# Key and value products of one batch as three products of rounded halves

**Profile.** How to read it: one execution, slowest core, us unless ns; L and a number is a source line. 1 busy time by engine, 2 the same in 40 slices (tenths; PEclk the granted TensorE clock), 3 DMA queues, 4 the chain that set the end, 5 groups by cost and what they waited for, 6 DMA issues and landing times.

```text
span 197.0 us, 3054 instructions
## 1 busy us (share of the span) xinstructions
PE 184.5 (94%) x1014; PEld 129.1 (66%) x1014; DVE 152.5 (77%) x368; ACT 112.6 (57%) x198; POOL 68.4 (35%) x96
## 2 busy tenths in 40 slices
PE   7789969989898998999999999999999998999994
PEld 2345538944443897898448898898988446874393
DVE  1898887988859979899446999475867996877943
ACT  3258768757597234468456352437865776667500
POOL 3778964261167210610545110545005810041000
PEclk9999999999999999999999999999999999999999
DMA  5999940000000000000000000000000000011003
GB/s 162 295 247 222 391 182 0 2 0 3 0 0 2 2 3 0 0 0 0 0 3 0 0 0 3 2 0 2 3 0 0 0 0 0 3 40 68 0 3 107
DMA packets 4351, 8.59 MB, mean 44 GB/s; under 512 B 496, under 2 KB 2672, under 8 KB 4080
## 3 DMA queue, kind: packets, MB, share of 16 engines
q1 hardware_dynamic: 3328, 6.16, 8.5%
q0 software_dynamic: 720, 2.16, 5.6%
q10 hardware_dynamic: 288, 0.08, 0.2%
HBM read 9.51 MB, written 1.05 MB: 54 GB/s over the span
## 4 chain that ended last, share of the span: by engine, by line
PE 71%; DVE 8%; issue 5%; ACT 2%; DVEq 0%
PE bank L1313 18%; PE bank L1386 11%; PE bank L1371 10%; PE bank L1443 9%; PE bank L1326 8%; PE bank L1357 5%; PE bank L1409 4%; PE bank L1397 4%; PE bank L1280 3%; DVE inner L918 2%; DVE mixed L918 2%; ACT sig_bf L623 1%; ACT hT L567 1%; DVE delta L959 1%; DVE e_inv L962 1%
## 5 line engine op out<-in xcount | busy, mean ns | idle before, releaser
L1326 PE MATMUL bank<-actT_bf,expert_gu 128*128 128x512 bf16 x176 | 42.6, 380 | 2.1 <-DVE inner L918 0.9
L623 ACT ACTIVATE sig_bf<-bank 128x512 bf16<-128x512 f32 x44 | 26.0, 597 | 16.3 <-PE bank L1326 14.3
L1326 PEld LDWEIGHTS bank<-actT_bf,expert_gu 128*128 128x128 bf16 x176 | 15.7, 98 | 24.9 <-DVE inner L918 3.8
L372 POOL TENSOR_TENSOR rstd<-var_eps,minus_half 128x2 f32<-128x2 f32 x16 | 11.6, 724 | 21.9 <-DVE var_eps L842 19.3
L1443 PE MATMUL bank<-val_hi,silu_hi 128*128 128x256 f32 x64 | 18.4, 288 | 0.0
L1443 PE MATMUL bank<-val_hi,silu_lo 128*128 128x256 f32 x64 | 18.1, 283 | 0.0
L1443 PE MATMUL bank<-val_lo,silu_hi 128*128 128x256 f32 x64 | 18.1, 283 | 0.0
L918 DVE TENSOR_TENSOR inner<-sig_bf,bank 128x512 bf16<-128x512 bf16 x22 | 14.7, 684 | 2.5 <-ACT sig_bf L623 1.9
L1037 DVE TENSOR_TENSOR inner<-inner,bank 128x512 f32<-128x512 f32 x16 | 10.4, 684 | 6.9 <-ACT inner L689 6.9
L918 DVE TENSOR_TENSOR mixed<-sig_bf,bank 128x512 bf16<-128x512 bf16 x22 | 14.7, 681 | 1.3 <-ACT sig_bf L623 1.2
L689 ACT ACTIVATE inner<-bank 128x512 f32<-128x512 f32 x16 | 9.0, 599 | 10.2 <-PE bank L1313 8.6
(11 more groups left out here) (130 smaller groups left out, 439.7 us busy)
## 6 DMA issues: line engine op xcount, KB each, us to landing
expert_gu<-in_expert_gu POOLq DMA_DIRECT2D x3, 384.0 KB, 5.3
X<-in_key SPq DMA_DIRECT2D x1, 1024.0 KB, 6.6
val_stage<-in_val SPq DMA_DIRECT2D x1, 1024.0 KB, 9.4
result<-X SPq DMA_DIRECT2D x3, 256.0 KB, 2.2
expert_down<-in_expert_down POOLq DMA_DIRECT2D x1, 704.0 KB, 7.3
X<-in_x SPq DMA_DIRECT2D x2, 256.0 KB, 3.8
X<-in_x SPq DMA_DIRECT2D x1, 512.0 KB, 8.4
kv_w<-in_rkv SPq DMA_DIRECT2D x1, 512.0 KB, 3.5
```

Of the source, the lines that this page charges most:

```text
L372: g.tensor_tensor(rstd[:, q, 0, tiles], var_eps[:, q, 0, tiles], minus_half[:, tiles], ALU.pow).then_inc(rstd_ready, 1)
L623: a(sig_bf[:, n % 2, :], ring_bank(n, 0)[:, :], ACT.Sigmoid).then_inc(act_read_ring, 1)
L1326: last = mm(ring_bank(n, side)[:, :], expert_gu[:, c, side, k, :], actT_bf[:, j % 2, k, :], start=(k == 0), stop=(k == KH - 1))
```

**Old kernel.**

| what | us |
|---|---|
| median of 3 runs | 198.44 (198.3 to 198.62) |
| the profiled execution's own time | 198.79 |
| its span | 197.0 |
| TensorE busy | 184.5 (94%) |
| VectorE busy | 152.5 (77%) |
| ScalarE busy | 112.6 (57%) |
| GpSimd busy | 68.4 (35%) |
| ScalarE rounding of 128x512 from SBUF (`silu_hi`), two in a row | 1.24 |
| VectorE remainder of 128x512 (`silu_lo`), two in a row | 1.29 |
| GpSimd remainder of 128x512 (`val_lo`), two in a row | 2.48 |
| ScalarE idle from the sigmoid at 62.56 to that at 67.67 | 4.51 |

**Computes.**

```python
h = _layer_norm(x, ln1_g, ln1_b)
hh = _time_shift(h)                              # one token back
k = (h * tm_mk + hh * (1 - tm_mk)) @ Wk.T        # 512x256 by 256x256
v = (h * tm_mv + hh * (1 - tm_mv)) @ Wv.T
r = (h * tm_mr + hh * (1 - tm_mr)) @ Wr.T
wkv = _wkv_run(k, v, tm_first, tm_decay)
x = x + jax.nn.sigmoid(r) * wkv @ Wo.T
```

**Change tried.** For batch 1, `rkv(1, 1)` and `rkv(2, 1)` become `kv_split(1)` and `kv_split(2)`. ScalarE rounds the key and value weights to fp32r once and GpSimd makes their remainder; ScalarE rounds the mixed inputs and VectorE makes their remainders. The halves of the weights lie in the batch 1 parts of `actT_hi` and `actT_lo`, those of the inputs in the slots of `silu_hi` and `silu_lo`. Batch 0 and both receptances stay as they were.

```diff
+        kv_w_hi, kv_w_lo = (w[:, 1].rearrange("p k s -> p (k s)") for w in (actT_hi, actT_lo))
+        kv_hi, kv_lo = ([w[:, KH * n:KH * (n + 1), :] for n in range(2)] for w in (silu_hi, silu_lo))
...
 # GpSimd
+            def split_kv_weights():
+                pool.wait_ge(kv_w_hi_ready, 1)
+                g.tensor_tensor(kv_w_lo, kv_w[:].rearrange("p w k m -> p (w k m)"), kv_w_hi.bitcast(f32),
+                                ALU.subtract).then_inc(kv_w_lo_ready, 1)
...
             split_key_weights(2)
+            split_kv_weights()
             inv_std(3)
...
 # ScalarE
+            def round_kv_weights():
+                act.wait_ge(kv_loaded, 16)
+                a(kv_w_hi, kv_w[:].rearrange("p w k m -> p (w k m)"), ACT.Copy).then_inc(kv_w_hi_ready, 1)
+
+            def round_mixed(w):
+                act.wait_ge(val_step, 2)
+                for k in range(KH):
+                    act.wait_ge(mixed_ready, 3 * KH + KH * w + (KH if w == 2 else k + 1))
+                    a(kv_hi[w - 1][:, k, :], mixed[:, w, k, :], ACT.Copy).then_inc(kv_hi_ready, 1)
...
-            experts(1, 8, EC)
+            experts(1, 8, 10)
+            round_kv_weights()
+            expert(1, 10)
...
             keep_inner_norm(4)
-            r_sigmoid(1)
+            round_mixed(1)
+            r_sigmoid(1, [0])
+            round_mixed(2)
+            r_sigmoid(1, [1])
             load_exp_table(1)
...
 # VectorE
+            def split_mixed(w):
+                for k in range(KH):
+                    dve.wait_ge(kv_hi_ready, KH * (w - 1) + k + 1)
+                    v.tensor_tensor(kv_lo[w - 1][:, k, :], mixed[:, w, k, :], kv_hi[w - 1][:, k, :].bitcast(f32),
+                                    ALU.subtract).then_inc(kv_lo_ready, 1)
...
             mix(1, 2)
+            split_mixed(1)
+            split_mixed(2)
             key_part(1)
...
 # TensorE
+            def kv_split(w):
+                n = STEP["rkv"[w], 1, 0]
+                w_hi, w_lo = (x.rearrange("p (w k m) -> p w k m", w=2, k=KH)[:, w - 1] for x in (kv_w_hi, kv_w_lo))
+                pe.wait_ge(kv_w_lo_ready, 1)
+                pe.wait_ge(kv_hi_ready, KH * w)
+                for m in range(KH):
+                    ring_free(n, m)
+                    ms = slice(m * P, (m + 1) * P)
+                    for k in range(KH):
+                        mm(ring_bank(n, m)[:, :], w_hi[:, k, ms], kv_hi[w - 1][:, k, :], start=(k == 0), stop=False)
+                    for k in range(KH):
+                        mm(ring_bank(n, m)[:, :], w_lo[:, k, ms], kv_hi[w - 1][:, k, :], start=False, stop=False)
+                    for k in range(KH):
+                        if m == 0:
+                            pe.wait_ge(kv_lo_ready, KH * (w - 1) + k + 1)
+                        last = mm(ring_bank(n, m)[:, :], w_hi[:, k, ms], kv_lo[w - 1][:, k, :],
+                                  start=False, stop=(k == KH - 1))
+                    last.then_inc(ring_filled, 1)
...
-            for w in range(3):
-                rkv(w, 1)
+            rkv(0, 1)
+            kv_split(1)
+            kv_split(2)
             key(0, 2)
             project_out(1)
```

More of the change, by code:

```diff
@@ L285, in macaron_kernel @@
         rwkv_ready = sem("rwkv_ready")
+        kv_lo_ready = sem("kv_lo_ready")
         silu_lo_ready = sem("silu_lo_ready")
@@ L302, in macaron_kernel @@
         e2_ready = sem("e2_ready")
+        kv_w_hi_ready = sem("kv_w_hi_ready")
+        kv_hi_ready = sem("kv_hi_ready")
         key_in_hi_ready = sem("key_in_hi_ready")
@@ L320, in macaron_kernel @@
         val_lo_ready = sem("val_lo_ready")
+        kv_w_lo_ready = sem("kv_w_lo_ready")
         x12_ready = sem("x12_ready")
@@ L645, in round_shared, with r_sigmoid @@
                     a(shared_main_hi[j % 2], sig_f[:, s, :], ACT.Copy).then_inc(shared_inner_hi_ready, 1)
-            def r_sigmoid(b):
+            def round_kv_weights():
[6 more added lines that the diff above has]
+                    a(kv_hi[w - 1][:, k, :], mixed[:, w, k, :], ACT.Copy).then_inc(kv_hi_ready, 1)
+            def r_sigmoid(b, chunks=range(KH)):
                 n = STEP["r", b, 0]
@@ L650, in r_sigmoid @@
                     act.wait_ge(gain_ready, KH * b)
-                for k in range(KH):
+                for k in chunks:
                     filled(n, k)
```

**Estimate beforehand.** TensorE was taken to bound the kernel where the change acts, with the added work hidden: 198.44 - 1.5 + 0.1 for small new waits = 197.05 us, between 196.6 and 197.9, with a chance of 0.90 for faster.

**Outcome.** The edit saved 0.5% of the run time.

The changed kernel took 197.40 us as the median of 6 runs (196.96 to 197.91), the kernel before 198.35 (198.16 to 198.62): a ratio of 0.995, with a 95% interval of 0.9933 to 0.9967, so faster by 0.95 us, with an interval of 0.65 to 1.33: clear of the scatter, and half a per cent of the whole.

A forecast was written before the change was run, and what follows sets the result against it.

The forecast's parts named there:

- TensorE's own time: Batch 1 receptance, key, value: TensorE sets the end and gives up about 1.5 us.
- The size of that term: Batch 1 key and value: 16 native records, 7.05 us, become 24 rounded products, 5.50 us.
- VectorE and ScalarE would hide the rounding and the remainders: Ahead of key's bias and first sigmoid: four 0.65 us subtractions fit 2.93 us idle, two 0.62 us roundings fit 2.22.
- an overrun of GpSimd costs nothing: Before the inverse deviation at 67.49: 2.5 us remainder fills 2.74 us; result first used at 70.83, some tenths over are free.
- 0.1 us for small waits: In the sum for the whole kernel: 0.1 us added for small new waits.
- The way to a slower kernel that the prediction named: GpSimd's subtraction slows VectorE's expert-weight products at 64.5; four subtractions delay `rwkv`; 199.2 us; chance of slower 0.05.
- a microsecond in the norm: At 64.5, VectorE's expert-weight products slowed by GpSimd's subtraction: norm and transposes a microsecond late.
- 1.5 us more from the four remainders: Ahead of batch 1 key's bias: four VectorE subtractions make `rwkv` late by another 1.5 us.

The follow-up runs named there:

- that kernel: GpSimd's weight remainder doubled to 128x2048 in one instruction, against the changed kernel: 200.27 us, ratio 1.0084 to the kernel before the change.

**Why the prediction was right.**

It forecast 197.05 us, 1.4 us below the kernel before; the measured gain is 0.95 us (0.65 to 1.33), and 1.07 us (0.99 to 1.47) when timed again. The forecast gain lies just outside the first interval and inside the second. The direction and the cause were right. Three sizes were a little off, all to the same side.

**The main cause of the gain is TensorE's own time.** In batch 1 the key and value products leave 16 native fp32 records of 0.43 us, 6.87 us in one piece; the change puts 24 products of rounded (fp32r) operands of 0.233 us in their place, 5.60 us. From the receptance to the output projection the chain of waits goes from 13.31 to 12.06 us, and the rest of the kernel keeps that: from the projection to the last write it is 88.05 us before and 87.97 after. A kernel with only the products changed and nothing prepared had the same 12.06 us and took 197.13 us; one with everything prepared but native products had 13.31 us and took 198.39, against 198.26 for the kernel before.

**The size of that term failed by 0.28 us.** The prediction took 7.05 us for the native records, two thirds of a chain piece of 10.57 us that also held the receptance. That piece is not even: its first 8 records, the receptance, take 3.70 us and the other 16 only 6.87. The piece carries its start in these 8: the weight loads come every 0.43 us throughout, and 8 times that is 3.44. In a kernel with the same preparation but native products the 16 stood in a row of their own, 6.87 us. And the prediction took 5.50 us for 24 split products from the channel-mix key, while these took 5.60. So 1.55 us, rounded to 1.5 in the sum, became 1.27. With the three terms of each product in the order of the key's products the 24 still took 5.60 us; why these products are 0.1 us slower in all than the key's was not found.

**That VectorE and ScalarE would hide the rounding and the remainders was right.** Four remainders of 0.62 us went into VectorE's 2.93 us idle ahead of the key's bias, which still came 0.32 us earlier than before, the roundings delayed the second sigmoid by 0.05 us, and `rwkv` kept its lead on the projection, 0.84 us after and 0.82 before. With none of the preparation made, receptance to projection took the same 12.06 us.

**The step that failed in kind was that an overrun of GpSimd costs nothing.** The prediction looked only at who waits for GpSimd's result: its 2.5 us weight remainder would fill an idle of 2.74 us, and the inverse deviation behind it was not wanted for another 3 us. The subtraction took 3.09 us, and what it held up was not its own successor but VectorE: a 128x2 addition that runs 0.17 us when alone took 0.58 us and ended with the subtraction. Of these 0.41 us VectorE had about 0.2 in hand. The rest made the last expert outputs late, and TensorE's 22 down products of the experts, of which the last 14 need them, took 2.63 us in place of 2.42. That is the 0.19 us by which the chain is longer up to the norm's transposes (45.96 us, not 45.77). With the weight remainder left out the addition took 0.17 us and the stretch 45.78; with it twice as wide, 2.19 us longer, the addition became 2.21 us longer (2.79 us), and the kernel took 200.27 us, or 199.48 to 199.78 in the executions whose clock stayed full. The prediction allowed 0.1 us for small waits; this one is 0.19. Why the subtraction took 3.09 us and not 2.5 was not tried. It began at 64.51, while a VectorE product with two SBUF inputs ran until 65.38, and another GpSimd instruction of 128x1024 takes 2.37 us later in the same kernel, so that product is the likely cause. At 2.5 us the subtraction would by estimate have ended at 67.01, just ahead of the addition at 67.04, and would hardly have held it.

The way to a slower kernel that the prediction named began at the same place, GpSimd's long subtraction beside VectorE, and gave it a microsecond in the norm, and 1.5 us more from the four remainders. The first was five times too large and named another victim: VectorE's product with the expert weights took 1.05 us beside the subtraction, 1.04 before, and the small addition was held instead. The second did not come.

The Trainium skill, SBUF — State Buffer, section "SBUF: two separate sides", says that VectorE and GpSimd share one pair of ports as an exclusive lock: whichever starts first keeps it for its whole instruction, be it a GpSimd instruction or a VectorE instruction in a two-port mode or with two SBUF inputs (the latter only against a GpSimd instruction that reads SBUF), and the other is blocked. The runs agree in both directions, though no row names the mode of the addition, which has one SBUF input: the addition grew with the length of GpSimd's one instruction (0.17, 0.58, 2.79 us for none, 128x1024 and 128x2048), and GpSimd's two value remainders took 4.74 us beside VectorE's four two-input remainders (2.49 us) and 2.52 us without them. The norm's statistics, with one SBUF input as well, were not held beside the subtraction (0.75 and 0.30 us, as before).

Taken together the trace has -1.25 + 0.19 + 0.01 - 0.08 = -1.13 us, inside both measured intervals; the -0.08 from the projection to the last write is scatter. Differences of 0.2 us between two of these kernels were read from the trace; the times alone don't separate them, since the start of the first products alone moves by up to 0.5 us from one execution to the next.

**What to carry to other kernels.**

Price a replacement on TensorE by rows that hold nothing else: a mean over a piece of the chain that begins with other products hides its start, which was worth 0.18 us of 1.5 here. When work goes to an idle GpSimd, look at what VectorE does in the same microseconds and not only at who waits for the result: here one small addition from SBUF to SBUF was held until GpSimd's instruction ended, while an addition with one input from PSUM (0.69 us) and the norm's statistics were not. The cost grew with what was left of GpSimd's instruction; that a shorter one, or one placed where VectorE idles, costs less follows from that, but no run here moved it. Roundings and remainders cost nothing where the engines that make them had been idle, waiting for TensorE.

**What the runs showed of the hardware.**

- A native fp32 product of 128x512 leaves two records and takes 0.86 us (6.87 us for 8 products); three fp32r products that stand in for it take 0.70 us. Splitting wins about 18% of TensorE's time for that work (5.60 us for 6.87).
- A VectorE instruction held by GpSimd shows no idle time ahead of it: its duration grows (0.17 to 2.79 us). A duration that is long for its shape is the thing to look for.
- A GpSimd instruction is held as well: two remainders took 4.74 us beside VectorE's remainders in place of 2.52. It cost nothing here: `rwkv` was ready 0.84 us ahead of the output projection in either case.
- TensorE's granted clock fell to half, 1.2 GHz, in one profiled execution after TensorE had stood idle for 2.24 us. The 14 products behind the wait so cost 1.02 us more, and the stretch behind them 0.42. Five of eight executions of that kernel had a mean clock of 0.991 and not 1.0; only one of them was profiled.
